# The order of twelve early count matmuls in a graph kernel

### What does this kernel compute?

```python
h = relu(layernorm(x))                          # x: 64 x 128 x 1024
x_norm = mean over batches of h, each node (1024) scaled to length 1
sim = (x_norm @ x_norm.T + 1.0) * 0.5
adj = (sim + gumbel0 > 1.0 - sim + gumbel1)     # 1024 x 1024, 0 or 1
nmask = clip(clip(adj + adj.T, 0, 1) + eye, 0, 1)
common = nmask @ nmask.T                        # counts of common neighbours
struct = where(adj_sym * (common > 1) > 0, common / common.max() * common, 0)
W = adj * struct
Wn = dinv[:, None] * W * dinv[None, :]          # dinv from W.sum(axis=0)
return x + (Wn applied to h @ weight) + bias
```

### What does the change do?

The last contributions (rows k = 2, 1, 0) are put in another order. The two matmuls of row 0's counts for each k keep their order among themselves; the `EARLY` ones of k = 2 move behind row 0's part for k = 1, and those of k = 1 move behind row 0's part for k = 0. `s_com` is raised after the eighth of the twelve matmuls instead of the tenth.

```diff
             turn(1)
-            common_early(2, (0, 0), (0, 1), *EARLY)
-            common_early(1, (0, 0), (0, 1), *EARLY)
+            common_early(2, (0, 0), (0, 1))
+            common_early(1, (0, 0), (0, 1))
+            common_early(2, *EARLY)
             common_early(0, (0, 0), (0, 1)).then_inc(s_com, 1)
+            common_early(1, *EARLY)
             common_early(0, *EARLY)
```

### Where does the old version spend its time?

One profiled execution on the slowest core, in us unless ns is written; L12 is line 12 of the kernel. 1 busy time (PEld: TensorE's weight loads), 2 busy tenths in 40 slices (PEclk: granted clock), 3 DMA queues, 4 the chain that ended last, 5 costly groups with the idle time before them and its releaser, 6 DMA issues.

```text
span 266.1 us, 3998 instructions; the slowest of 8 cores (263.1 to 266.1 us)
## 1 busy us (share of the span) xinstructions
PE 215.0 (81%) x1016; PEld 144.2 (54%) x1016; DVE 206.3 (78%) x464; ACT 153.9 (58%) x214; POOL 149.4 (56%) x100
## 2 busy tenths in 40 slices
PE   0008588978887765699989998999999989999994
PEld 0002245544554221237455666788878868888883
DVE  1688999789998877983896798899986286865945
ACT  2036888889998877953054666892256163744400
POOL 4015787847775876799880129000089854565552
PEclk9999999999999999999999999999999999999999
DMA  7999999999999999999700700000012442331412
GB/s 180 308 310 365 331 343 350 276 321 346 329 354 330 330 283 339 335 332 330 230 9 3 237 0 2 1 1 2 0 39 79 160 119 75 122 121 42 148 49 79
DMA packets 17078, 50.65 MB, mean 190 GB/s; under 512 B 1824, under 2 KB 3744, under 8 KB 16928
## 3 DMA queue, kind: packets, MB, share of 16 engines
q1 hardware_dynamic: 17056, 50.40, 57.3%
HBM read 46.20 MB, written 4.19 MB: 189 GB/s over the span
## 4 chain that ended last, share of the span: by engine, by line
PE 40%; DMA 32%; DVE 8%; issue 6%; ACT 5%; POOL 5%; SPq 2%; DVEq 0%; ACTq 0%; POOLq 0%
DMA stream<-x 30%; PE ps L1162 19%; PE ps L1176 5%; PE ps L1079 5%; ACT stream L495 4%; POOL xres L475 2%; PE ps L996 2%; DMA xres<-x 2%; SPq L371 2%; PE ps L1044 2%; PE ps L1056 1%; DVE masked L816 1%; POOL total L472 1%; PE ps L993 1%; PE ps L1109 1%
## 5 line engine op out<-in xcount | busy, mean ns | idle before, releaser
L695 DVE BATCH_NORM_STATS2 stats<-stream 128x6 f32<-128x512 f32 x128 | 84.7, 678 | 20.2 <-DMA stream<-x 19.8
L430 POOL TENSOR_TENSOR node_sums<-node_sums,stream 128x1024 f32<-128x1024 f32 x26 | 61.4, 2361 | 22.6 <-ACT stream L495 21.9
L996 PE MATMUL ps<-stream,ident_r 128*128 128x512 f32 x112 | 53.9, 606 | 20.3 <-ACT stream L495 20.3
L495 ACT ACTIVATE stream<-stream,shift,rstd 128x1024 f32<-128x1024 f32 x54 | 63.9, 1230 | 6.7 <-DVE shift L685 5.7
L996 PEld LDWEIGHTS ps<-stream,ident_r 128*128 128x128 f32 x112 | 19.2, 189 | 49.5 <-issue 49.4
L472 POOL TENSOR_TENSOR total<-total,columns 128x512 f32<-128x512 f32 x13 | 19.0, 1464 | 19.8 <-DVE total L927 19.8
L996 PE MATMUL ps<-own,ident_r 128*128 128x512 f32 x16 | 9.6, 731 | 22.7 <-ACT own L495 22.7
L1162 PE MATMUL ps<-w_high,h_digits 128*128 128x512 f32 x112 | 27.5, 389 | 0.0
L1162 PE MATMUL ps<-w_diff,h_digits 128*128 128x512 f32 x112 | 27.5, 389 | 0.0
L1162 PE MATMUL ps<-w_low,h_digits 128*128 128x512 f32 x104 | 25.7, 391 | 0.9 <-DVE h_digits L873 0.8
L924 DVE TENSOR_TENSOR first<-first,ps 128x512 f32<-128x512 f32 x13 | 8.9, 683 | 19.9 <-POOL xres L475 11.5
(11 more groups left out here) (123 smaller groups left out, 365.8 us busy)
## 6 DMA issues: line engine op xcount, KB each, us to landing
stream<-x SPq DMA_DIRECT2D x64, 512.0 KB, 16.5
xres<-x SPq DMA_DIRECT2D x8, 512.0 KB, 4.4
out<-xres SPq DMA_DIRECT2D x15, 256.0 KB, 2.0
thresholds<-edges SPq DMA_DIRECT2D x2, 896.0 KB, 19.7
thresholds<-edges SPq DMA_DIRECT2D x2, 768.0 KB, 21.1
thresholds<-edges SPq DMA_DIRECT2D x2, 640.0 KB, 18.9
stream<-diagonals SPq DMA_DIRECT2D x1, 1024.0 KB, 17.7
thresholds<-edges SPq DMA_DIRECT2D x2, 512.0 KB, 16.4
```

What stands on the lines that cost most here:

```text
L430: pool.tensor_tensor(hsum[:, :], hsum[:, :], h_of(p, 0), ALU.add).then_inc(s_pool_sum, 1)
L495: act.activation(h_of(p, b), xin[:, p % XPAIRS, b, :], ACT.Relu, bias=shift[:, n:n + 1], scale=rstd[:, n:n + 1]).then_inc(s_h, 1)
L695: return dve.bn_stats(stats[:, t % 2, c // 2, 6 * f:6 * f + 6], xin[:, p % XPAIRS, b, half(f)])
L996: return pe.matmul(ps[:, f, :], ident[:, :], h_of(p, b)[:, half(f)], start=p == 0, stop=True, skip_group_check=True)
```

### What were the times without the change?

| | |
|---|---|
| time, median of 3 runs | 267.63 us (267.13 to 268.26) |
| profiled execution, own time | 268.33 us |
| its span on the slowest core (core 2) | 266.1 us |
| spans of the 8 cores | 263.1 to 266.1 us |
| busy: TensorE / VectorE / ScalarE / GpSimd | 81% / 78% / 58% / 56% |
| TensorE busy in 140 to 150 us | 10.00 us |
| TensorE busy in 160 to 165 us | 3.83 us |
| granted clock in 140 to 190 us | 1.00 |

### What was expected?

The prediction took TensorE to lead from 144.5 us, with row 1's counts the first anyone is late for. It summed 267.63 + 0.35 - 0.0 to near 267.9 us, with 267.2 to 268.7 us holding it 8 times in 10.

### Did it help?

About level: a run takes 0.42% more time than it did.

| | before | after |
|---|---|---|
| time, median (15 runs each, same sessions) | 267.18 us (266.58 to 268.99) | 268.25 us (267.7 to 269.71) |
| ratio, with its 95% interval | | 1.0042 [1.0027, 1.0057] |
| profiled execution, own time | 268.33 us | 268.32 us |
| its span on the slowest core | 266.1 us (core 2) | 265.3 us (core 0) |
| TensorE busy in 140 to 150 us of its own core | 10.00 us | 9.10 us |

The change costs about 1.1 us in this comparison. A few executions of these programs ran in a slower state at a lower granted clock, among them ones of 278.48 and 289.96 us; medians and ratios are of the others. The single profiled executions don't show it in their spans, since one execution differs from the next by more than that; they show it by stages.

The account below looks back on a forecast made before the run.

Parts of the forecast that it names:

- What bounds the stretch: From 144.5 us, where counting begins, TensorE leads; the first count anyone else is late for is row 1's.
- The stall: Ahead of node row 1's load, TensorE is done at about 144.96 us and waits some 0.3 to 0.4 us.
- 0.05 us earlier at best: Row 0's counts come after 8 matmuls instead of 10, 0.43 us less, minus TensorE's wait.
- The size of the wait: Copy of about 0.60 us from 144.51 us plus some 0.15 us hand-over; row 1's counts about 0.35 us later.
- How it passes to the end: Row 1's counts, about 0.35 us later, pass that delay down the chain to the end.
- The time: Whole kernel: 267.9 us predicted; chance 0.90 within 0.5%, 0.04 faster and 0.06 slower by over 0.5%.

Follow-up runs that it names:

- the kernel with the longest stall: Kernel before with the same twelve matmuls in the order rows 0, 1, 2, so TensorE waits for ScalarE's very last copy; 269.56 us beside 267.85 us, ratio 1.0068.

### Why was the prediction right, and where its size was off?

**What bounds the stretch: right.** The prediction said that TensorE leads from the start of the counting and that the first counts anyone is late for are row 1's. With the two right-half matmuls of k = 1 alone moved behind row 0's counts, row 0's mask came 0.43 us sooner and row 1's not at all.

**The stall: right, and the main cause.** TensorE reaches the first matmul of k = 1, which needs ScalarE's copy for row 2 of the turned graph, before that copy is there, and no matmul behind it starts in the meantime, though the two moved ones of k = 2 were ready. Before the change four matmuls of k = 2 filled the time until the copy was there, all but 0.06 us; afterwards two did. The next weights were loaded 0.82 us after the start of ScalarE's last copies before, 0.81 us after the change. The two matmuls taken out of that gap had cost nothing in it; put behind it they cost their full length, 2 x 0.215 = 0.43 us, and row 1's mask came 0.43 us later on all eight cores, in all three traces of the changed kernel. With the matmuls of k = 2 alone moved, the trace had the same 0.33 us of idle TensorE and the same 5.53 us from the copies to row 1's mask (5.10 us before); with those of k = 1 alone moved, it had no stall beyond the one before.

**Row 0's counts "0.05 us earlier at best": right.** They came 0.00 us earlier (2.41 us after the copies in both): two matmuls fewer ahead, minus a gap that grew by as long as they take.

**The size of the wait: too small.** The prediction had 0.35 us, from a copy of 0.60 us and a hand-over of some 0.15 us, for which it named no row. The copy took 0.60 us, as estimated, but 0.22 us passed from its end to the weight load, on all eight cores and in both kernels; the load's own row of before, at 145.33 us, was already this late. The prediction held that four matmuls filled the time until then and reckoned the wait from an estimate of when the copy lets TensorE go on, 145.25 us. But the weight loader had been idle 0.36 us ahead of the load at 145.33 us, and that load came 0.46 us behind the one before it where others follow at 0.215 us: the copy already set its time. So two matmuls fewer ahead of it could not make it any sooner, and behind it they cost their whole length, 2 x 0.215 = 0.43 us, which needs no estimate of the copy or the hand-over. The Trainium skill (Perfetto Trace Analysis, the section on DVE and Act instructions) says that the semaphore update becomes visible to all engines only behind the end that the profiler reports; by that rule such a gap belongs between two bars that wait for each other, and this trace has it, 0.24 us from the copy to the matmul in the chain of waits. The timeline itself prints 0.33 us of idle TensorE, not 0.43 us. The same page of the Trainium skill (section on Tensor Engine instructions) says that a matmul's reported end is computed from its size and not observed; the trace agrees, as four matmuls add 0.86 us to the chain, 0.215 us each, while a pair of them is drawn 0.59 us long. By starts, TensorE waited 0.49 us after the change and 0.06 us before. Starts, not ends, give the loss.

**How it passes to the end: right for longer delays; for the change itself the executions can't tell.** With eight matmuls more in this place (1.72 us) the mean span of all cores rose by 1.62 us, and with TensorE stalled for 1.11 us, so that row 1's mask came 1.14 us later, it rose by 1.14 us, each good to some 0.1 us by the scatter of the executions. Every stage from row 1's mask to the second batch's products kept its length within 0.03 us in every kernel. For the changed kernel the mean span rose by 0.11 and 0.30 us in the two sessions that have spans of both kernels, and with the matmuls of k = 2 alone moved by 0.22 us. That is less than 0.43 us each time, and with those of k = 1 alone moved, where row 1's mask was not late at all, it rose by 0.14 us. So the stall is seen as far as the second batch, and that all of its 0.43 us reach the end of the changed kernel isn't shown.

**The time: in the range, but the move was forecast too small, and only part of it is explained.** Forecast was +0.35 us in all. Timed three times beside the kernel before, the changed kernel gave ratios of 1.0042 [1.0027, 1.0057], 1.0011 [0.9985, 1.0038] and 1.0040 [1.0021, 1.0058]; their plain mean, 1.0031, is +0.8 us. That the forecast time of 267.9 us lies as near as it does to the measured 268.25 us owes something to luck: it starts from a median of 3 executions, 267.63 us, where 15 gave 267.18 us. The stall accounts for at most 0.43 us of the +0.8 us. The rest, some 0.4 us, stays open. It isn't in any stage between the last copies and the second batch. The stages around them scatter by more than that from one execution to the next: the input and graph stage had means of 142.3, 144.0 and 143.4 us in three profiled executions of the same changed kernel. About as much as the rest lies outside the spans, 0.3 and 0.4 us in the two sessions that have spans of both kernels: the time minus the longest span of its execution was on average 1.9 and 1.8 us before, 2.5, 2.2 and 2.2 us for the changed kernel, 2.5 us with the matmuls of k = 2 alone moved, 2.0 us with those of k = 1 alone moved, and 1.55 us with eight matmuls added. It follows neither the stall nor the amount of work (the kernel with the longest stall had 2.0 us), and no row of the profile covers it. That kernel, too, had more time than its stall: a ratio of 1.0068 [1.0041, 1.0095], +1.8 us, for 1.14 us. Whether the rest belongs to this order of instructions or to something else about the program isn't known.

### What carries over to other kernels?

When an engine that leads works through several ready pieces just ahead of one that isn't ready, count what they cover before moving any of them away: here two matmuls of 0.215 us each were free in the gap and cost 0.43 us behind it. Moving a result forward is worth something only if its consumer is on the path; VectorE sat idle 1.20 us after the mask that the change meant to feed, so nothing could come of it. To judge a change of a few tenths of a microsecond, measure stages from one fixed instruction to another on all cores (they agreed to 0.03 us), since whole executions of one and the same pair of kernels gave ratios from 1.0011 to 1.0042. But such stages see nothing of what lies outside them, and here that was about as much again: some 0.4 us that no stage explains. And before a gap on one engine is priced, look whether a row of the kernel before shows that engine waiting there already: its weight loader idle for 0.36 us ahead of the load at 145.33 us said that the copy, and not the four matmuls, set the time of that load.

### What did the runs show of the hardware?

- From the end of a ScalarE copy in its record to the start of the TensorE weight load that waited for it passed 0.22 us, on all 8 cores, in every kernel in which a load waited for that copy; the matmul started 0.03 us behind the load. With the longest stall the load that waited for the last, shorter copy came 0.22 us behind its end too. From the end of a VectorE mask to the matmul that waited for it passed 0.14 us (149.48 to 149.62 us in the chain of waits after the change).
- A time can hold 1.5 to 3.2 us more than the span of its slowest core, and this surplus differs by program: 1.50 to 1.64 us in all 12 executions with eight matmuls added, 1.65 to 3.20 us in those of the changed kernel, 1.49 to 2.76 us in those of the kernel before.
- TensorE's idle time of 1.11 us with the longest stall, after 10.7 us of which it was busy 10.15 us (133 to 143.7 us), didn't lower its clock: the granted clock was 1.00 (the level of 2.4 GHz) from 144 to 150 us and from 150 to 170 us, as in the kernel before.
